# Causal attention: row maxima of four heads in four row tiles, with two score banks and the sums in halves

### What does this kernel compute?

```python
q = apply_rope((x @ Wq.T).reshape(b, t, H, D).transpose(0, 2, 1, 3))   # H = 16, D = 32
k = apply_rope((x @ Wk.T)[:, None])                                    # one head for all
v = (x @ Wv.T)[:, None]
scores = jnp.einsum('bhqd,bokd->bhqk', q, k) * D ** (-0.5)
scores = jnp.where(causal[None, None], scores, -jnp.inf)
probs = jax.nn.softmax(scores, axis=-1)
attn = jnp.einsum('bhqk,bokd->bhqd', probs, v)
```

### What does the change do?

The maxima use only the rounded parts of queries and keys: 32 rows in place of 96. New tiles hold the rounded queries of the four heads of a group on 128 partitions (`qm`, a ring of four), and the rounded keys four times, once for each row tile (`km`). A unit of maxima is now four banks, one for each row tile, and its matmuls go round the four row tiles; a unit waits until the four reductions of the unit before it have read their banks. The scores keep two banks in place of three, the maxima have four. The values of the period before stand between the second and the third group of scores, the maxima behind the fourth. The sums over the keys are taken in two halves of 256 columns, in two periods. The full queries keep three slots in place of four.

```diff
-        SLOTS = 4
+        SLOTS, MSLOTS = 3, 4
...
-        SBANKS, MBANKS, OUT, DEN = 3, 3, 6, 7
+        SBANKS, MBANKS, OUT, DEN = 2, HG, 6, 7
+        HALF = HG * P // 2
...
-        most = lambda p: 5 if p < 64 else 4
+        most = lambda p: 2 if p < 64 and p % 4 == 3 else 1
...
-                 for h in range(0, H, n)]
+                 for h in range(0, NG, n)]
...
+            qm = [qm_first] + [sb(st, f"qm{r}", [P, NG, CQ], f32r) for r in range(1, MSLOTS)]
...
+            km = [km_first, sb(st, "km1", [P, T], f32r)]
...
-                def maxima(m):
+                def maxima(m, banks):
...
-                    if m >= MBANKS:
-                        pe.wait_ge(s_read, m - MBANKS + 1)
+                    if m >= 1:
+                        pe.wait_ge(s_read, MBANKS * (m - 1) + banks[-1] + 1)
...
-                        mm = nc.tensor.matmul(psum[:, bank, i * w:(i + 1) * w], qs[r][0:SR, h + i, cols],
-                                              ks[batch(g) % 2][0:SR, k:k + w],
-                                              start=(i == 0 or not diag), stop=not diag)
+                        for j in banks:
+                            rows = slice(j * D, (j + 1) * D)
+                            mm = nc.tensor.matmul(psum[:, max_bank(j), i * w:(i + 1) * w], qm[r][rows, h + i, cols],
+                                                  km[batch(g) % 2][rows, k:k + w],
+                                                  start=(i == 0 or not diag), stop=not diag)
...
                     for u in range(UN):
-                        mm = nc.tensor.matmul(psum[u * D:(u + 1) * D, DEN, :], ones[:, :], src[:, u, :],
-                                              start=begin, stop=end)
+                        mm = nc.tensor.matmul(psum[u * D:(u + 1) * D, DEN, col:col + width], ones[:, :],
+                                              src[:, u, col:col + width], start=begin,
+                                              stop=(end and col + width == 2 * HALF))
...
-                for p in range(NP + 2):
+                    maxima(m, ALL)
+                for p in range(max(sums_in) + 1):
                     if p < NP:
                         g, j = periods[p]
-                        todo = list(of_period[p])
                         for u in range(UN):
-                            if u == UN // 2 and p in shift_in:
-                                shift(shift_in[p])
-                            for m in todo[len(todo) * u // UN:len(todo) * (u + 1) // UN]:
-                                maxima(m)
+                            if u == UN // 2:
+                                if p > 0:
+                                    values(p - 1)
+                                if p in shift_in:
+                                    shift(shift_in[p])
                             scores(p, u)
-                    if 0 < p <= NP:
+                        for m in of_period[p]:
+                            maxima(m, ALL)
+                    elif p == NP:
                         values(p - 1)
-                    if p in sums_in:
-                        sum_up(sums_in[p])
+                    for n in range(len(sums)):
+                        if sums_in[n] == p:
+                            sum_up(n)
...
                 def largest(m):
                     g, c, k, w, h, n = units[m]
-                    dve.wait_ge(s_mx, m + 1)
-                    nc.vector.reduce_max(mparts[:, g % MB, h:h + n, c],
-                                         psum[:, max_bank(m), :].rearrange("p (h w) -> p h w", w=w), axis=AX.X
-                                         ).then_inc(s_read, 1)
+                    for j in range(HG):
+                        dve.wait_ge(s_mx, m + 1)
+                        nc.vector.reduce_max(mparts[:, g % MB, j, h:h + n, c],
+                                             psum[:, max_bank(j), :].rearrange("p (h w) -> p h w", w=w), axis=AX.X
+                                             ).then_inc(s_read, 1)
```

More of the change, by code:

```diff
@@ L83, in build @@
     pos = sb(top, "pos", [P, TOPK, NT], i32)
-    Q_LOADS, K_LOADS = 3 * 16, 2 * 16
+    Q_LOADS, K_LOADS = 3 * 16, 6 * 16
     mid = ExitStack()
@@ L91, in build @@
     vs_first = sb(mid, "vs0", [P, QT, D])
-    s_q_first, s_k_first = sem(mid, "s2_q0"), sem(mid, "s2_k0")
+    qm_first = sb(mid, "qm0", [P, NG, 2 * P], f32r)
+    km_first = sb(mid, "km0", [P, T], f32r)
+    s_q_first, s_k_first, s_qm_first = sem(mid, "s2_q0"), sem(mid, "s2_k0"), sem(mid, "s2_qm0")
     def load_queries(eng, q, s, c):
@@ L98, in load_queries, with load_rounded, load_keys @@
                           q_dram[part].rearrange("g j d n -> d (g j) n")[:, :, n:n + 2 * P]).then_inc(s, 16)
-    def load_keys(eng, k, v, s, b):
+    def load_rounded(eng, q, s, c):
+        n = 2 * P * c
+        eng.dma_start(q[:, :, :].bitcast(f32), q_dram[0].rearrange("g j d n -> (j d) g n")[:, :, n:n + 2 * P]
+                      ).then_inc(s, 16)
+    def load_keys(eng, k, km, v, s, b):
+        for j in range(HG):
+            eng.dma_start(km[j * D:(j + 1) * D, :].bitcast(f32), k_dram[0:D, b * T:(b + 1) * T]).then_inc(s, 16)
         eng.dma_start(k[:, :].bitcast(f32), k_dram[:, b * T:(b + 1) * T]).then_inc(s, 16)
@@ L193, in _ @@
                     wait_alone(pool, s_q[r], 32 + 32 * (T // CH) * (NG // 2))
-                load_keys(pool, ks_first, vs_first, s_k_first, 0)
+                load_rounded(pool, qm_first, s_qm_first, 0)
+                load_keys(pool, ks_first, km_first, vs_first, s_k_first, 0)
                 load_queries(pool, qs_first, s_q_first, 0)
@@ L344, in attention @@
         for p in reversed(range(NP)):
-            while left and len(of_period[p]) < most(p) and units[left - 1][0] and p < shift_at[units[left - 1][0]]:
+            while left and len(of_period[p]) < most(p) and units[left - 1][0] and p < shift_at[units[left - 1][0]] - 1:
                 left -= 1
@@ L350, in attention @@
                 g = units[m][0]
-                assert periods[p][0] + MB > g and (g // QC < SLOTS or p > last[(g // QC - SLOTS) * QC + QC - 1] + 2)
+                assert periods[p][0] + MB > g and (g // QC < MSLOTS or p > first[(g // QC - MSLOTS) * QC + 1] + 1)
         last_unit = {u[0]: m for m, u in enumerate(units)}
@@ L364, in attention @@
         pair_at = {b: k for k, (a, b) in enumerate(pairs)}
-        sums = []
+        sums, sums_in, sum_end = [], [], {}
         for p, (g, j) in enumerate(periods):
             if p in pair_at or p == last[g]:
[L368 to L371, removed]
+                begin = j in (0, 1)
+                at = p + 2
+                if sums:
+                    at = max(at, sums_in[-1] + (1 if begin else 0))
+                if p in pair_at:
+                    sums += [(g, pair_at[p], p, 0, HALF, begin, p == last[g]),
+                             (g, pair_at[p], p, HALF, HALF, False, p == last[g])]
+                    sums_in += [at, at + 1]
+                else:
+                    sums.append((g, None, p, 0, 2 * HALF, begin, True))
+                    sums_in.append(at)
+                    assert at < p + RING
+                sum_end[g] = sums_in[-1]
+        sums_done = {s[0]: n + 1 for n, s in enumerate(sums)}
+        pair_sum = {s[1]: n for n, s in enumerate(sums) if s[1] is not None}
         PIECES = 4
@@ L377, in attention @@
             for i in range(PIECES):
-                pieces_in[max([last[g] + 3] + [p + 1 for p in list(pieces_in)[-1:]])] = (g, i)
+                pieces_in[max([sum_end[g] + 1] + [p + 1 for p in list(pieces_in)[-1:]])] = (g, i)
         normal_in = {g: p for p, (g, i) in pieces_in.items() if i == PIECES - 1}
@@ L381, in attention @@
         assert all(normal_in[g] < last[g + ENDS] + 2 for g in range(TILES - ENDS))
+        assert max(sum_end.values()) < LAST
         piece_at = {}
@@ L387, in attention @@
                 piece_at[p] = len(piece_at)
-        assert len(piece_at) == NSPLIT and len(sums_in) == len(sums)
+        assert len(piece_at) == NSPLIT
         with ExitStack() as st:
             qs = [qs_first] + [sb(st, f"qs{r}", [SR + 1, H, CQ], f32r) for r in range(1, SLOTS)]
+            qm = [qm_first] + [sb(st, f"qm{r}", [P, NG, CQ], f32r) for r in range(1, MSLOTS)]
             ks = [ks_first, sb(st, "ks1", [SR + 1, T], f32r)]
+            km = [km_first, sb(st, "km1", [P, T], f32r)]
             vs = [vs_first, sb(st, "vs1", [P, QT, D])]
@@ L399, in attention @@
             attn = sb(st, "attn", [P, 2, HG, P])
-            mparts = sb(st, "mparts", [P, MB, H, PARTS])
+            mparts = sb(st, "mparts", [P, MB, HG, NG, PARTS])
             mfull = sb(st, "mfull", [P, MB, H])
@@ L407, in attention @@
             s_k = [s_k_first, sem(st, "s2_k1")]
+            s_qm = [s_qm_first] + [sem(st, f"s2_qm{r}") for r in range(1, MSLOTS)]
+            rounded = lambda c: (s_qm[c % MSLOTS], 16 * (c // MSLOTS) + 16)
             q_loaded = lambda c: (s_q[c % SLOTS], Q_LOADS * (c // SLOTS) + Q_LOADS)
```

(92 more changed lines are left out.)

### What does the profiler show before the change?

The page is one execution under the profiler, slowest core; times in us unless marked ns, Lnnn a source line. Parts: engine busy times, 40 slices in busy tenths (PEclk is TensorE's granted clock), DMA queues, the critical chain, the costliest instruction groups (busy, mean ns, idle before and its releaser), DMA issues. The chain is left out here.

```text
span 4802.5 us, 70238 instructions
## 1 busy us (share of the span) xinstructions
PE 4482.6 (93%) x23502; PEld 2955.6 (62%) x23589; DVE 2593.8 (54%) x4264; ACT 1953.0 (41%) x3508; POOL 1915.8 (40%) x1319
## 2 busy tenths in 40 slices
PE   6778999999999999999997995989999999998999
PEld 5654445444444445444443554868888888876888
DVE  4336887778776877778772554312222222221777
ACT  1113556656665566656663111112222222221554
POOL 0003657656765667656663002621111111111555
PEclk9888999999999999999999997999999999999999
DMA  4453212232222312132113445221112311134555
GB/s 162 160 159 95 79 39 72 66 87 66 74 66 61 87 54 72 59 84 67 45 51 98 167 166 196 60 100 57 59 59 103 111 57 61 57 133 173 178 182 172
DMA packets 232216, 467.07 MB, mean 97 GB/s; under 512 B 27133, under 2 KB 96638, under 8 KB 229070
## 3 DMA queue, kind: packets, MB, share of 16 engines
q1 hardware_dynamic: 187698, 323.44, 19.1%
q0 software_dynamic: 44320, 140.98, 11.2%
HBM read 282.62 MB, written 181.18 MB: 97 GB/s over the span
## 5 line engine op out<-in xcount | busy, mean ns | idle before, releaser
L654 DVE TENSOR_REDUCE mparts<-psum 128x1 f32<-128x512 f32 (+2 forms) x2176 | 1371.9, 682 | 484.6 <-PE psum L538 299.2
L429 POOL TENSOR_TENSOR both<-probs 128x1024 f32<-128x1024 f32 x512 | 1224.2, 2412 | 784.2 <-ACT probs L604 724.0
L604 ACT ACTIVATE probs<-psum 128x512 f32<-128x512 f32 x2176 | 1183.8, 600 | 778.9 <-PE psum L512 627.7
L538 PE MATMUL psum<-ks,qs 96*128 96x512 f32 (+2 forms) x2816 | 999.5, 395 | 43.4 <-DVE mparts L654 25.3
L512 PE MATMUL psum<-qs,ks 97*128 97x512 f32 x2176 | 927.2, 429 | 23.3 <-DMA qs<-mrow 17.3
L538 PEld LDWEIGHTS psum<-ks,qs 96*128 96x128 f32 x2816 | 516.1, 195 | 584.7 <-DVE mparts L654 376.6
L868 PE MATMUL psum<-wbuf,e_xh 128*128 x2176 | 642.1, 376 | 43.8 <-issue 42.3
L553 PE MATMUL psum<-probs,vs 128*32 128x512 f32 x4352 | 588.5, 613 | 0.0
L512 PEld LDWEIGHTS psum<-qs,ks 97*128 97x128 f32 x2176 | 421.9, 195 | 110.6 <-ACT probs L604 48.3
L868 PEld LDWEIGHTS psum<-wbuf,e_xh 128*128 128x128 f32 x2176 | 406.1, 190 | 103.0 <-issue 66.2
L947 DVE SCALAR_TENSOR_TENSOR e_h<-psum,rlist,e_g 128x448 f32<-128x448 f32 x136 | 93.0, 684 | 679.3 <-ACT e_g L909 679.3
(11 more groups left out here) (181 smaller groups left out, 5422.6 us busy)
## 6 DMA issues: line engine op xcount, KB each, us to landing
wbuf<-w_dram SPq DMA_DIRECT2D x20, 2816.0 KB, 13.7
qs<-q_dram POOLq DMA_DIRECT2D x96, 512.0 KB, 6.8
r_dram<-y SPq DMA_DIRECT2D x136, 256.0 KB, 2.0
raw<-in_w_all SPq DMA_DIRECT2D x64, 396.0 KB, 4.2
w_dram<-whi SPq DMA_DIRECT2D x64, 396.0 KB, 2.4
w_dram<-wlo SPq DMA_DIRECT2D x64, 396.0 KB, 3.2
xt<-in_x_t POOLq DMA_DIRECT2D x16, 1024.0 KB, 7.9
q_dram<-qhi SPq DMA_DIRECT2D x64, 256.0 KB, 2.1
```

The lines of the kernel that those rows point to most:

```text
L429: pool.tensor_tensor(both[:, k % 2, u:u + 2, :], probs[:, a % RING, u:u + 2, :], probs[:, b % RING, u:u + 2, :], ALU.add).then_inc(s_both, 1)
L538: mm = nc.tensor.matmul(psum[:, bank, i * w:(i + 1) * w], qs[r][0:SR, h + i, cols], ks[batch(g) % 2][0:SR, k:k + w], start=(i == 0 or not ...
L604: nc.scalar.activation(probs[:, p % RING, u, :], psum[:, score_bank(n), :], ACT.Exp, scale=SCALE).then_inc(s_ex, 1)
L654: nc.vector.reduce_max(mparts[:, g % MB, h:h + n, c], psum[:, max_bank(m), :].rearrange("p (h w) -> p h w", w=w), axis=AX.X).then_inc(s_re ...
```

### How fast was the old version?

| | before |
|---|---|
| time, median of 3 runs | 4788.52 us (4785.48 to 4790.61) |
| the profiled execution's own time | 4804.2 us |
| its span | 4802.5 us |
| TensorE busy in the span | 4482.6 us (93%) |
| VectorE busy | 2593.8 us (54%) |
| ScalarE busy | 1953.0 us (41%) |
| GpSimd busy | 1915.8 us (40%) |
| mean granted TensorE clock | 0.967 |

### Did it help?

New time over old: 0.9979, so close to no change.

| | time, median | against the kernel before |
|---|---|---|
| before | 4792.03 us (20 runs) | |
| after | 4784.24 us (20 runs) | 0.9979 [0.9971, 0.9987] |

The gain is 8 us where 220 were forecast. The profiled execution of the kernel after has a span of 4783.1 us and a mean granted clock of 0.954 (0.967 before).

What follows compares the result with a forecast made beforehand. The prediction took VectorE to become the limit in place of TensorE: the stage's 2,190 us less 1,850 for 544 periods, less 120 given back, leaves a 220 us gain, hence 4,570 us, range 4,470 to 4,720 us.

Steps and rivals of the forecast that it cites:

- 220 were forecast: Whole kernel: gain left from the stage's 2,190 us after 1,850 us for 544 periods and 120 us given back.
- 300 were forecast: Maxima matmuls on TensorE: 0.56 us shed a set, about 300 us over 544 sets.
- TensorE sets the pace: Where the change acts, 520 to 1500 us: TensorE is busy 964 of 980 us, VectorE 758.
- A set takes one matmul's time and a little for each start, 0.40 us: Four maxima matmuls in four row tiles on TensorE: 0.40 us a set in place of about 0.96.
- Halved sums, masks and scores keep their columns: TensorE's other matmuls: halved sums, masks and scores keep their columns; no added time was put down for them.
- VectorE becomes the limit, 3.1 us a period: Maxima reductions: 2.47 us for four plus 0.65 refill; 1,850 us for 544 periods, part of TensorE's gain unused.
- Two score banks leave ScalarE's copies no slack: ScalarE's copies at tile ends lose their slack; 120 us given back for this and TensorE's clock together.
- Its new idle time may lower TensorE's clock: TensorE's new idle time may lower its clock; 120 us given back for this and ScalarE's copies together.
- The other side: Row tiles run serially, TensorE sheds nothing, each period adds about 0.2 us waiting on four banks: 4,900 us; slower 0.11.

### Why the prediction of 4,570 us was wrong

**The main cause.** The row tiles did what they were meant to do, but the new order splits TensorE's work into more stretches of different array shapes, and every change of shape costs. So TensorE shed about 113 us where 300 were forecast, and waits for VectorE, with the lower clock behind them, took 106 us of that back: the kernel went from 4792 to 4784 us.

The 113 us are measured by leaving VectorE half of its reading: with the reductions of the maxima cut to half of the columns, and TensorE's work and order as in the changed kernel, the kernel took 4678 us, against 4791 for the kernel before. TensorE then waited as long as in the kernel before (49 against 47 us from 400 to 2560 us) and spent as long at the lower clock in the attention (68 against 69 us), so the difference is what its work had shed.

Where it went shows in a period without masks or waits, which fell only from 3.50 to 3.33 us. The four maxima banks fell from 0.94 (four times 0.235) to 0.44 us, 0.50 less. The scores, now in two runs of two, rose from 1.13 to 1.33 us, because each run of full-array matmuls pays about 0.2 us beyond its columns. The values and sums rose from 1.43 to 1.56 us, since they no longer stand together and each half sum pays its own entry. Together that leaves 0.17 us a period, 92 us if all 544 periods gained as much; where the rest of the 113 us lies was not broken down.

That the order costs time was also measured without the row tiles. With the new order and the halved sums alone the kernel before became slower by 134 us, 2.9% [2.7, 3.0]: 4925 us. With the values amid the scores alone it took 4858 us, 1.4% [1.2, 1.6] more, by the same matmuls in another order. An estimate from these numbers, 544 times 0.50 us less 134, gives 138 us, near the 113 measured. No run had the row tiles in the old order, so what they would gain there is not shown.

The Trainium skill, TensorEngine Tiling (Array Packing), section "Tiling Modes", says that changing the tiling mode, not just the tile, drains TensorE. This case's traces are in keeping with it: the first matmul of a full-array run takes 0.34 us and the last 0.33, those between 0.235, while values followed by sums, in column tiles both, take 0.88 us in place of 0.99. What the price consists of is not shown: the runs do not separate an emptying of the array from the load of the next weights, which at the start of a run begins with the matmul (both at 2025.08 us in the kernel after) and within a run ahead of it (at 2010.90 us for a matmul at 2011.13 in the kernel before).

**The waits for VectorE.** With the halved reductions the changed kernel took 106 us less, while its regular period stayed at 3.32 us. TensorE's waits for reductions fell from 99.5 to 34.8 us, and its time at the lower clock from 158 to 68 us. Behind a wait of 3.17 us scores took 1.48 us in place of 0.73 and values 1.93 in place of 1.07, so the 90 us at the lower clock are worth about 45: an estimate, which with the 65 us of waits makes 110, as much as the profiled executions differ (4783 and 4673 us). By the starts of the exponentials 34 us of it came from the first 66 periods, 68 from the other 478, and 8 from the sets ahead of the loop.

In the first 64 periods every fourth may hold two whole sets of four banks, and the second waits about 3 us for the first. The first 66 periods took 342 us, longer than in the kernel before (307 us). With at most one set in a period they took 256 us, 86 less than with two. Half of that, 43 us, went to the 12 more sets that then stand ahead of the loop, so the kernel took 4741 us, 43 less.

Point by point:

- "TensorE sets the pace": right, also after the change. In a regular period it has no gap.
- "A set takes one matmul's time and a little for each start, 0.40 us": right in size, 0.44 measured. The starts are not what it pays for: the four matmuls of a set start within 0.01 us, and the 0.2 us beyond one matmul's 0.235 stand where the shape changes, before and behind the set.
- "Halved sums, masks and scores keep their columns": true of the columns, and the step that failed. The forecast took equal columns for equal time and so put the changes of shape at nothing. Scores, values and sums grew by 0.33 us a regular period, and of the 0.50 us that the maxima shed 0.17 remained.
- "VectorE becomes the limit, 3.1 us a period": did not come about in a regular period, as TensorE stayed above it. VectorE's turn there is 3.04 us, close to the forecast (2.48 for four reductions, 0.56 from the first matmul of a set to the first reduction); TensorE needs 3.33, where 3.50 less 0.56 would have been 2.94. So cutting the reductions from 2.48 to 1.42 us did not change that period. The forecast's own sums left VectorE no clear limit either: TensorE's 2,190 us less 300 are 1,890, above the 1,850 put down for VectorE. The wait for whole sets costs where two sets fall into one period or VectorE has other work.
- "Two score banks leave ScalarE's copies no slack": it cost next to nothing. From 400 to 2560 us TensorE waited 0.9 us for the exponentials that free a score bank and 1.6 us for a copy of the outputs.
- "Its new idle time may lower TensorE's clock": right, and concentrated. From 460 to 700 us the granted clock was 0.85, with idle times of 2.6 to 4.1 us ahead of most of its falls; with one set in a period it was 0.99 there.
- The other side, "row tiles run one after another": did not come about. The maxima's TensorE time fell from 1000 to 290 us.

### What carries over to other kernels?

Cost a matmul stream by its runs as well as by its columns: count how often the array's shape changes in one turn of the loop, and take the price of a first and a last matmul of a run from the trace. Tiling a part of the work four ways pays only beyond the changes of shape that it brings, so it should help to put matmuls of one shape side by side before splitting anything into halves; the runs here show the price of pulling them apart, and none tried the row tiles with the old order. A unit of work that must be finished whole before the next one can start is best spread evenly; two in one turn stalled TensorE for about 3 us and cost it clock behind the stall.

### What did the hardware show beyond the expected?

- A run of two, of four and of eight full-array matmuls of 512 columns, between runs of tiles, takes 0.67, 1.12 and 2.08 us: about 0.2 us beyond 0.235 for each matmul, at all three lengths.
- Values directly followed by sums, both in column tiles, take 0.88 us until the sums start; followed by full-array matmuls they take 0.99.
- Four matmuls in four row tiles of 512 columns and 32 rows take 0.44 us with the changes of shape, against 0.94 for four in the full array. The Trainium skill, TensorEngine Tiling (Array Packing), section "Overview", states a speedup of up to 4 for a small dimension of at most 32; here it was 2.1.
